# Reordering the attention slots of a Perceiver layer and giving keys and values a fixed PSUM bank each

### What does this kernel compute?

```python
x = x + xattn(layernorm(x), ctx_2048, mask, ...)      # x: 16 x 64 x 256
# in xattn:
k = (cond @ wk.T + bk)                                # cond: 16 x 1601 x 256
v = (cond @ wv.T + bv)
scores = einsum('bhnd,bhld->bhnl', q, k) * inv_sqrt_d + mask[:, None]
attn = softmax(scores, axis=-1)
o = einsum('bhnl,bhld->bhnd', attn, v)
return w8a8_linear(o, wo, bo)                         # int8-style quantised output projection
```

### What does the change do?

In each slot TensorE's order was: groups one and two of the turns, keys, values, groups three and four, scores, the small matmuls, products of the slot before. It becomes: groups one and two, keys, products of the slot before, groups three and four, values, the small matmuls, scores. Keys (and the small matmuls) always use the bank `kv_proj`, values and products always `chain`. On ScalarE the copy of the products moves from the start of the slot after to the place behind the high part of the keys, and the copy of the values goes behind the groups three and four; on VectorE the copy of the tokens goes ahead of the masking. The waits are adapted.

```diff
-                def pv(n, u, b, project):
+                def pv(n, u, b, valued):
 
                     s, m, j = u // PAIRS, (u // 4) % 2, u % 4
                     pe.wait_ge(s_ta, 3 * n + 3)
                     pe.wait_ge(s_td, n + 1)
                     if u % PAIRS == 0:
                         pe.wait_ge(s_vo, VN * b + VN)
-                    if project:
-                        pe.wait_ge(s_klo, 10 + n)
+                    if valued:
+                        pe.wait_ge(s_vo, VN * (b + 1) + u % PAIRS)
                     else:
-                        pe.wait_ge(s_oc, n - 1)
-                        if u == PAIRS - 1:
-                            pe.wait_ge(s_vo, VN * B)
-                        elif u == PAIRS + 4:
-                            pe.wait_ge(s_tok, B - 1)
-                        elif u == PAIRS:
-                            pe.wait_ge(s_oqt, LASTI)
-                        elif u == PAIRS + 2:
-                            pe.wait_ge(s_y, LASTI)
-                        elif u == SLOTS - 2:
-                            pe.wait_ge(s_xnt, LASTI)
-                    bank = bank_v[(u + 1) % 2]
+                        after(pe, s_oc, n)
                     for lt in range(LT - 1):
                         z = lt % 4
-                        mm = pe.matmul(bank[32 * z:32 * z + 32, 0:P], vt[s][:, lt, m * P + 32 * j:m * P + 32 * j + 32],
+                        mm = pe.matmul(bank_c[32 * z:32 * z + 32, 0:P], vt[s][:, lt, m * P + 32 * j:m * P + 32 * j + 32],
                                        pt[u % 2][:, lt, :], start=(lt < 4), stop=False, skip_group_check=True)
 
                     for z in range(4):
-                        mm = pe.matmul(bank[32 * z:32 * z + 32, 32 * z:32 * z + 32],
+                        mm = pe.matmul(bank_c[32 * z:32 * z + 32, 32 * z:32 * z + 32],
                                        vt[s][0:LAST, LT - 1, m * P + 32 * j:m * P + 32 * j + 32],
                                        pt[u % 2][0:LAST, LT - 1, 32 * z:32 * z + 32], start=False, stop=True, skip_group_check=True)
                     mm.then_inc(s_pv, 1)
...
                         if project:
-                            if u % PAIRS == 1:
-                                after(pe, s_oc, n - 2)
-                            else:
-                                pe.wait_ge(s_vo, VN * (b + 1) + max(u % PAIRS - 1, 0))
+                            pe.wait_ge(s_klo, 8 + n)
                             if u % PAIRS == 5 and not (first and u == 5):
                                 pe.wait_ge(s_tok, b)
                             if u == 9 and not first:
...
                                 pe.wait_ge(s_y, i)
                             if u == 15 and not first:
                                 pe.wait_ge(s_xnt, i)
-                            keys(pe, 2 * i + (h + 2) // 2, 4 * (h % 2) + j, bank_v[u % 2])
-                        if valued:
-                            if first and u == 1:
-                                pe.wait_ge(s_klo, 9)
-                            after(pe, s_oc, n - 1)
-                            values(pe, u % PAIRS - 1, bank_v[(u + 1) % 2])
+                            keys(pe, 2 * i + (h + 2) // 2, 4 * (h % 2) + j, bank_x)
+                        if not (first and u == 0):
+                            pv(n - 1, u - 1 if u else SLOTS - 1, 2 * i + (u - 1) // PAIRS,
+                               (u - 1) % PAIRS > 0 and not (last and u > PAIRS))
                         turn(i, u, 2)
                         turn(i, u, 3)
+                        if valued:
+                            pe.wait_ge(s_oc, n)
+                            values(pe, u % PAIRS - 1, bank_c)
+                        if u in (4, 8, 10, 12, 14) and not (first and u != 12):
+                            if project:
+                                pe.wait_ge(s_klo, 9 + n)
+                            elif u == 8:
+                                pe.wait_ge(s_klo, 8 + n)
+                            elif u == 10:
+                                pe.wait_ge(s_oqt, i)
+                            elif u == 12:
+                                pe.wait_ge(s_y, i)
+                            else:
+                                pe.wait_ge(s_tok, B - 1)
+                            if u in (4, 12):
+                                tokens(b - 1, 1 - u // PAIRS)
+                            else:
+                                front_pe(pe, i - 1, {8: 0, 10: 1, 14: 2}[u], bank_x)
                         hh, c = (h + 2, 0) if j == 3 else (h + 1, j + 1)
                         if not (last and hh > 3):
                             scores(i, hh, c)
-                        if u % PAIRS == 4 and not (first and u == 4):
-                            if valued:
-                                pe.wait_ge(s_vo, VN * (b + 1) + u % PAIRS)
-                            else:
-                                pe.wait_ge(s_oc, n - 1)
-                            tokens(b - 1, 1 - u // PAIRS, bank_v[(u + 1) % 2])
-                        if u in (8, 10, 14) and not first:
-                            if valued:
-                                pe.wait_ge(s_vo, VN * (b + 1) + u % PAIRS)
-                            else:
-                                pe.wait_ge(s_oc, n - 1)
-                            front_pe(pe, i - 1, {8: 0, 10: 1, 14: 2}[u], bank_v[(u + 1) % 2])
-                        if not (first and u == 0):
-                            pv(n - 1, u - 1 if u else SLOTS - 1, 2 * i + (u - 1) // PAIRS, project)
...
-                        if not (first and u < 2):
-                            uo = (u - 2) % SLOTS
-                            if uo % 4 == 0:
-                                after(act, s_om, 4 * i + (u - 2) // 4 - 1)
-                            out_copied(n - 2, uo)
                         early = j != 3 and not (last and u + 1 >= SLOTS)
                         late = j == 3 and not (last and u + 1 >= SLOTS)
                         if early:
                             exp(i, u + 1)
                         turned_out(i, u, 0)
                         if project:
-                            keys_high(act, 4 * (h % 2) + j, 9 + n, bank_v[u % 2])
+                            keys_high(act, 4 * (h % 2) + j, 9 + n, bank_x)
+                        if not (first and u == 0):
+                            uo = (u - 1) % SLOTS
+                            if uo % 4 == 0:
+                                after(act, s_om, 4 * i + (u - 1) // 4 - 1)
+                            out_copied(n - 1, uo)
                         if late:
                             exp(i, u + 1)
-                        if valued:
-                            values_out(act, 1 - u // PAIRS, u % PAIRS - 1, VN * (b + 1) + u % PAIRS, bank_v[(u + 1) % 2])
                         turned_out(i, u, 2)
                         turned_out(i, u, 3)
+                        if valued:
+                            values_out(act, 1 - u // PAIRS, u % PAIRS - 1, VN * (b + 1) + u % PAIRS, bank_c)
                         if u in (8, 10, 14) and not first:
-                            front_act(act, i - 1, {8: 0, 10: 1, 14: 2}[u], bank_v[(u + 1) % 2])
+                            front_act(act, i - 1, {8: 0, 10: 1, 14: 2}[u], bank_x)
...
-                            keys_low(dve, 4 * (h % 2) + j, 9 + n, bank_v[u % 2])
+                            keys_low(dve, 4 * (h % 2) + j, 9 + n, bank_x)
+                        if u % PAIRS == 4 and not (first and u == 4):
+                            b = 2 * i + u // PAIRS - 1
+                            tokens_out(b, i if u > PAIRS else i - 1, 1 - u // PAIRS)
                         hh, c = (h + 2, 0) if j == 3 else (h + 1, j + 1)
                         if not (last and hh > 3):
                             masked(i, hh, c)
-                        if u % PAIRS == 4 and not (first and u == 4):
-                            b = 2 * i + u // PAIRS - 1
-                            tokens_out(b, i if u > PAIRS else i - 1, 1 - u // PAIRS, bank_v[(u + 1) % 2])
```

More of the change, by code:

```diff
@@ L499, in perceiver_program @@
             bank_4 = [bank_s[0], bank_s[1], bank_s[2], bank_o]
-            bank_v = [bank_x, bank_c]
             xs = sb(ph, "x_tile", [P, C])
@@ L739, in pv, with tokens @@
                     mm.then_inc(s_pv, 1)
-                def tokens(b, s, bank):
+                def tokens(b, s):
                     pe.wait_ge(s_ot, 2 * b + 2)
@@ L746, in tokens @@
                     for p in range(PAIRS):
-                        pe.matmul(bank[r, 32 * p:32 * p + 32], ot[s][:, p, :], fold[:, :], start=True, stop=True)
+                        pe.matmul(bank_x[r, 32 * p:32 * p + 32], ot[s][:, p, :], fold[:, :], start=True, stop=True)
                     for h in range(2):
-                        mm = pe.matmul(bank[r, C + PAIRS * h:C + PAIRS * (h + 1)], ident_f[:, h * N:(h + 1) * N], sums[s][:, :],
```

(22 more changed lines are left out.)

### What did one profiled run look like?

One profiled execution on the slowest core, in us unless ns is written; L12 is line 12 of the kernel. 1 busy time (PEld: TensorE's weight loads), 2 busy tenths in 40 slices (PEclk: granted clock), 3 DMA queues, 4 the chain that ended last, 5 costly groups with the idle time before them and its releaser, 6 DMA issues. The chain is left out here.

```text
span 1141.7 us, 30521 instructions
## 1 busy us (share of the span) xinstructions
PE 1055.8 (92%) x11938; PEld 921.1 (81%) x11938; DVE 687.8 (60%) x1841; ACT 630.0 (55%) x1237; POOL 395.4 (35%) x416
## 2 busy tenths in 40 slices
PE   4799999999999999999999999986588789999997
PEld 3679889889898898888988989875366677888886
DVE  7766666666666766766666666663367344555554
ACT  1546777776767666777676676766233222322331
POOL 5233153251432523415325234111225414444441
PEclk9879999999999999999999999999799599999999
DMA  5222031230320303303113032010000014343331
GB/s 165 55 73 75 16 88 37 53 93 2 89 68 27 88 16 79 75 16 93 52 38 93 2 89 66 2 55 20 28 2 2 15 36 111 103 120 98 116 110 55
DMA packets 37729, 69.01 MB, mean 60 GB/s; under 512 B 4816, under 2 KB 29136, under 8 KB 37600
## 3 DMA queue, kind: packets, MB, share of 16 engines
q1 hardware_dynamic: 37600, 67.23, 21.6%
HBM read 66.11 MB, written 1.11 MB: 59 GB/s over the span
## 5 line engine op out<-in xcount | busy, mean ns | idle before, releaser
L895 DVE CUSTOM_DVE_ANT_0 probs<-scores,mask 128x384 f32<-128x384 f32 (+1 forms) x384 | 200.4, 572 | 142.9 <-PE scores L686 74.8
L704 PE MATMUL turned<-ident_f,probs 128*128 128x128 f32 (+1 forms) x1664 | 232.8, 278 | 18.7 <-ACT probs_t L833 17.5
L824 ACT ACTIVATE probs<-probs,neg_max 128x1601 f32<-128x1601 f32 x128 | 208.5, 1629 | 14.2 <-DVE neg_max L903 14.2
L704 PEld LDWEIGHTS turned<-ident_f,probs 128*128 128x128 f32 (+1 forms) x1664 | 182.8, 141 | 32.2 <-ACT probs_t L833 18.3
L833 ACT ACTIVATE probs_t<-turned 128x512 f32<-128x512 f32 (+1 forms) x384 | 171.4, 484 | 17.9 <-PE turned L704 17.9
L637 POOL TENSOR_TENSOR out_masked<-out_copied,group 128x512 f32<-128x512 f32 x32 | 33.3, 1040 | 290.4 <-ACT out_copied L840 290.4
L1413 PE MATMUL turned<-x_high,wgu_parts 128*128 128x512 f32 x400 | 129.3, 405 | 2.8 <-POOL wgu_parts L998 2.2
L158 POOL TENSOR_TENSOR ctx_parts<-ctx_raw,ctx_parts 128x768 fp32r<-128x768 f32 x64 | 114.9, 1796 | 5.1
L909 DVE COPY probs_t<-turned 128x512 f32<-128x512 f32 x128 | 88.2, 689 | 16.3 <-PE turned L704 14.8
L686 PE MATMUL scores<-keys_hi,queries 32*128 32x384 f32 (+1 forms) x768 | 87.2, 401 | 4.7 <-DVE neg_max_chunks L895 2.5
L1413 PEld LDWEIGHTS turned<-x_high,wgu_parts 128*128 128x128 f32 x400 | 74.2, 195 | 17.1 <-issue 2.4
(11 more groups left out here) (224 smaller groups left out, 1999.8 us busy)
## 6 DMA issues: line engine op xcount, KB each, us to landing
ctx_raw<-in_ctx_t SPq DMA_DIRECT2D x48, 384.0 KB, 3.3
mask<-in_mask SPq DMA_DIRECT2D x32, 400.2 KB, 6.1
ctx_raw<-in_ctx_t SPq DMA_DIRECT2D x16, 450.0 KB, 3.8
wgu<-in_w_gu SPq DMA_DIRECT2D x25, 256.0 KB, 3.8
combine_rows<-combine_rows SPq DMA_DIRECT2D x20, 256.0 KB, 4.0
wdn<-in_w_dn SPq DMA_DIRECT2D x25, 128.0 KB, 3.9
combine_rows<-combine_rows SPq DMA_DIRECT2D x4, 448.0 KB, 3.9
combine_rows<-combine_rows SPq DMA_DIRECT2D x4, 384.0 KB, 3.6
```

Source lines behind the costliest of these rows:

```text
L704: mm = pe.transpose(bank_t[g % 2][0:rows, q * P:(q + 1) * P], sm[(u // 4) % 2][u % 4][:, lt * P:lt * P + rows], ident_f[:, :])
L824: act.activation(sm[m][j][:, :], sm[m][j][:, :], ACT.Exp, bias=nmin[:, m, j:j + 1], scale=-1.0, accum_out=sums[s][:, 4 * m + j:4 * m + j + ...
L895: dve.tensor_tensor_reduce(out=sm[m][j][:, CO[c]:CO[c] + CH[c]], in0=bank_4[j][:, 0:CH[c]], in1=mk[s][:, CO[c]:CO[c] + CH[c]], scale=-1.0, ...
```

### How long did it take before?

| what | value |
|---|---|
| median of three runs | 1141.61 us (1141.29 to 1144.72) |
| the profiled execution | 1143.5 us, its span 1141.7 us |
| TensorE busy in the span | 1055.8 us (92%) |
| VectorE busy | 687.8 us (60%) |
| ScalarE busy | 630.0 us (55%) |
| GpSimd busy | 395.4 us (35%) |
| mean granted TensorE clock | 0.964 of full speed |

### What did the forecast say?

TensorE was taken to bound the attention stage; added waits of 3.5 us per tile, 24 us over seven tiles, less 3 and perhaps 1 us given back, made +20 us: 1161 us predicted, range 1143 to 1174.

### Did it help?

New time over old: 1.0387, so slower.

The changed kernel takes 1186.07 us (median of four runs, 1183.29 to 1189.15) against 1142.63 us of the kernel before: a ratio of 1.0387, 95% interval 1.0364 to 1.0409. It is slower by some 43 us, more than twice the forecast 20 us, and outside the range. The profiled execution has a span of 1187.3 us. First the page of the kernel after: span, busy times, and the granted clock in 40 slices.

A forecast was written before the change was run, and what follows sets the result against it.

The forecast's parts named there:

- TensorE is the bound, and the change, which alters no arithmetic, can only lengthen or shorten waits.: Attention stage: TensorE busy 187.74 of 190 us, all its waits worth about 2.3 us, so only waits can change.
- The masking ends 0.86 us later against the next slot's turns, at 2.1 us, while the fourth group is wanted at 3.2 us.: VectorE's masking ends about 2.1 us after the next slot's first turn, before 1.25; TensorE wants the fourth group at 3.2.
- The waits of slots 5 and 12 grow by 1.5 and 1.3 us.: TensorE waits for VectorE's second-group copy after the parts behind slots 4 and 11: 1.5 and 1.3 us more per tile.
- The wait of slot 6 grows by 0.7 us.: TensorE waits 0.7 us more per tile for VectorE's copy after the part behind slot 5, which takes 1.35 us.
- The change adds nothing else.: Attention stage: no arithmetic added or removed; beyond the waits, 24 us over seven tiles, no further cost was counted.
- the counter-case: New matmul neighbours save 0.2 us in each of 128 slots, 26 us, ending near 1136 us; chance of faster 0.14.
- About 4 us are given back.: Third group's ScalarE wait in slots 0 and 8 covered, 3 us; perhaps 1 us in the ScalarE-paced last tile.

The follow-up runs named there:

- only the second part moved: Changed kernel with VectorE's second part of the output projection moved from behind slot 5's masking to ahead of slot 6's; 1166.02 us, ratio 1.0220.
- early products: Kernel before with the products put ahead of the scores, banks as they were; 1196.04 us, ratio 1.0486.

### Why was the prediction wrong?

The main cause of the 43 us is TensorE waiting in slots 5, 6 and 12 of each tile for VectorE's copy of the second group of turns, which stands behind masking and a part of the output projection. With these parts put ahead of the masking and nothing else altered, the changed kernel took 1147.22 us, 0.6% above the kernel before instead of 3.9%. This mechanism was forecast. What failed is the size of one wait, that of slot 6, and a term left at nothing, that of the new neighbours of the matmuls; each put the sum 12 to 13 us too low. Slots are meant as lengths in the profiled executions, from the first turn of one to that of the next, in the mean of the six inner tiles.

- *TensorE is the bound, and the change, which alters no arithmetic, can only lengthen or shorten waits.* The first half is right: in the window from 290 to 480 us TensorE was busy 187.7 of 190 us before, 179.4 after. The second is not, as the bullet on the neighbours shows.
- *The masking ends 0.86 us later against the next slot's turns, at 2.1 us, while the fourth group is wanted at 3.2 us.* Right: 2.11 us in the trace, and the third group starts 2.94 us into the slot, some 0.35 us before the fourth.
- *The waits of slots 5 and 12 grow by 1.5 and 1.3 us.* Right within 0.4 us: they cost 1.13 and 1.28 us, as the slots' lengths with and without the parts behind the masking show (6.92 against 5.79, 8.32 against 7.04). Two inputs were off, though. The part behind slot 4 was priced at the 2.12 us of the kernel before, where its first operation ran beside GpSimd and took 0.89 us; in the kernel after it begins before GpSimd's, that operation took 0.42 us, and the part 1.65 us. And the part of slot 12 was priced at 2.1 us from the one tile in which it takes so long, with 1.75 us in five others. These lines are of the kernel before and, the last, of the kernel after:

```profile
466.72 1.04 POOL L637 TENSOR_TENSOR out_masked<-out_copied,group 128x512 f32<-128x512 f32 x1 [22.14 <-ACT out_copied L840]
467.15 0.89 DVE L561 TENSOR_TENSOR o_all<-o_all,bv 128x256 f32<-128x256 f32 x1
...
469.27 0.69 DVE L909 COPY probs_t<-turned 128x512 f32<-128x512 f32 x1 [0.17 <-DVE front_scales L564]
...
391.08 0.42 DVE L560 TENSOR_TENSOR o_all<-o_all,bv 128x256 f32<-128x256 f32 x1
```

- *The wait of slot 6 grows by 0.7 us.* This is the step that failed. Slot 6 lost 2.9 us a tile, which is 13 us more in six tiles than forecast. I priced the part before it at the 1.35 us of the kernel before. But the masking's later end puts the part exactly where GpSimd, released by the same slot's keys, begins to split the third context chunk, and then its two last operations, 0.29 us each alone, took 0.72 to 0.96 and 1.65 us. In two of the six tiles the granted clock then fell to 0.50 for some 3 us, which made the slot 1.3 to 1.5 us longer still. With GpSimd's split made to wait for the part, slot 6 took 6.43 instead of 8.78 us and the kernel 1170.18 us (2.5% above before instead of 3.9%). The trace before held the hint: the part's first operation took 0.63 us there and ended 0.15 us behind GpSimd's subtraction (472.03 to 473.72 us), and 0.35 us for the last two tiles, whose parts have no split beside them (lines below).
  The Trainium skill, "SBUF — State Buffer", section "Who interferes with whom", says that a tensor_scalar of VectorE in a two-port mode and a GpSimd operation exclude each other for a whole instruction. By that rule these operations end just behind GpSimd's, and the traces agree, with 0.15 us between the ends in each of the 36 tiles where they met.

```profile
472.03 1.69 POOL L158 TENSOR_TENSOR ctx_parts<-ctx_raw,ctx_parts 128x768 fp32r<-128x768 f32 x1
...
473.24 0.63 DVE L566 TENSOR_SCALAR o_all<-o_all,front_scales 128x256 f32<-128x256 f32 x1
...
474.59 0.68 DVE L909 COPY probs_t<-turned 128x512 f32<-128x512 f32 x1
```

- *The change adds nothing else.* This failed too. The sum had no term for the matmuls' neighbours; the counter-case named 0.2 us a slot, but in the other direction. Measured, one more change of tiling a slot (four instead of three, among whole-array matmuls, 32-row scores and 32-column products) costs about 0.15 us: the eleven slots of a tile without a special wait took 66.0 against 64.3 us together, which is 12 us in seven tiles, and a plain slot 5.84 against 5.64 us. It took 5.79 us when only the scores were put ahead of the last two groups of turns in the kernel before, also with four changes; that alone cost 0.5%. With the products put ahead of the scores there, and three changes as before, it stayed at 5.64 us. The Trainium skill, "TensorEngine Tiling (Array Packing)", section "Key Properties", says that a change of tiling mode drains the engine. No trace shows a drain as such; they are in keeping with one, in that the keys and the values took 0.10 and 0.17 us more to their follower's start once this was a tiled matmul.
- *About 4 us are given back.* Right in kind and, for the last slots, too little: slots 0 and 8 are 0.45 us a tile shorter, and the last seven slots, where ScalarE sets the pace, took 28.2 us with the waits gone, against 32.7 us before (these are slots 8 to 14 of the last tile). With the waits away the kernel's span was 6.2 us above that of the kernel before: 1.5 us a tile in six tiles (93.8 against 92.3 us), 9.1 us; 2.7 us in the first tile and the first half of the last; 4.4 us back in the last slots; and, ahead of the tiles and behind them, 1.2 us more and 2.4 us less, which was not followed up.
- One more term was not in the sum: the clock. In the profiled execution of the changed kernel those seven slots took 34.5 us, as the granted clock fell to its lower level from about 822 us on, while they still ran (0.64 in the mean of 822 to 845 us); with only the second part moved, and with GpSimd's split held back, they took 29.4 us. The three other executions of the changed kernel had spans of 1181.5 to 1186.0 us at mean clocks of 0.959 to 0.961 against this one's 1187.3 us at 0.955, so between 1 and 6 us of its span belong to this execution. Why the clock falls at different points was not settled.

The sum, worked out for the profiled spans (1187.3 against 1147.9 us with the parts moved): six tiles of 5.25 us make 31.5, the last tile's first eight slots 1.7, and the last seven slots, mostly by the clock, 6.3. Those are 39.5 us of waits and clock; the 6.2 us of the rest (1147.9 against 1141.7 us), mostly the order of the matmuls, come on top. Keys and products in fixed banks were not tried without the new order, so their share of the 6.2 us stays open.

### What carries over to other kernels?

When work on one engine is moved later in a cycle, price what stands behind it on the other engines in program order, above all the odd cycles that carry extra work; and place such extra work in front of an instruction that waits anyway, not behind it. Then ask what the moved work will run beside: a duration taken from the old trace holds only for the old company. Here one part grew by it from 1.35 to 2.9 us, and another shrank from 2.1 to 1.65 us. Read such a duration in more than one cycle, as the one shown may be the odd one. And count, for a new order of matmuls, how often whole-array and tiled ones follow each other.

### What did the runs show of the hardware?

- VectorE's tensor_scalar operations on 128 x 256 did not run beside a GpSimd operation that had begun before them: in the 36 tiles with a split beside the part of slot 6 (six in each kernel but the one that holds the split back), such an operation ended 0.15 us behind GpSimd's, after up to 1.67 us instead of 0.29 or 0.35. One that had begun before GpSimd's kept its time; GpSimd's subtraction then took 1.84 instead of 1.69 us where VectorE's operation had begun just before it (299.09 and 299.16 us, with only the second part moved). In one tile the two began within 0.01 us of each other, and VectorE's kept its 0.29 us.
- VectorE's tensor_tensor that adds `bv` to `o_all` (128 x 256, both inputs in SBUF) took 0.89, 1.45 and 1.75 us instead of 0.42 when a GpSimd tensor_tensor had begun before it (in the kernel before, with early products, and with the parts moved), and each time ended 0.28 us behind that one. VectorE's scalar_tensor_tensor into `keys_lo`, which reads one operand from PSUM, took its usual 0.61 or 0.62 us in the seven cases of the kernel before in which it ran wholly beside GpSimd's subtraction.
- After TensorE had worked 1.47 of 3.5 us, its granted clock was 0.50 for about 3 us, in two of six like cases of one execution, with 2.13 and 2.35 us of idleness in one piece before it; in the kernel with early products it fell in three of five, after 1.70 to 1.94 us. Behind the single gaps of 1.36 us and less, in slots 5 and 12 of the changed kernel, the values kept their 1.59 us, so the clock stayed up.
